# Attention projections as seven products of quarters, with the key weights applied to the queries

**Trace summary.** The page is one execution under the profiler, slowest core; times in us unless marked ns, Lnnn a source line. Parts: engine busy times, 40 slices in busy tenths (PEclk is TensorE's granted clock), DMA queues, the critical chain, the costliest instruction groups (busy, mean ns, idle before and its releaser), DMA issues.

```text
span 1156.5 us, 18353 instructions; the slowest of 8 cores (1151.0 to 1156.5 us)
## 1 busy us (share of the span) xinstructions
PE 1142.9 (99%) x6138; PEld 599.4 (52%) x6138; DVE 609.2 (53%) x907; ACT 448.1 (39%) x737; POOL 275.7 (24%) x354
## 2 busy tenths in 40 slices
PE   8999999999999999999999999999999999999996
PEld 3444444444444455454454557888874444444442
DVE  3545555633343142454432457876666675576865
ACT  4443333432232021223211334666564443336664
POOL 0000000000000011122111234533223333279882
PEclk9999999999999999999999999999999999999999
DMA  7455366653153152456546665776436654566662
GB/s 190 138 178 166 108 200 200 200 173 101 49 160 119 28 95 75 119 170 163 146 116 169 174 187 147 226 213 198 144 122 188 192 167 135 174 227 231 224 219 91
DMA packets 141932, 182.77 MB, mean 158 GB/s; under 512 B 44048, under 2 KB 95504, under 8 KB 141840
## 3 DMA queue, kind: packets, MB, share of 16 engines
q1 hardware_dynamic: 134512, 155.92, 45.0%
q0 software_dynamic: 7328, 25.69, 7.6%
HBM read 108.18 MB, written 64.49 MB: 149 GB/s over the span
## 4 chain that ended last, share of the span: by engine, by line
PE 98%; DVE 1%; DMA 1%; issue 0%; ACT 0%; DVEq 0%; POOLq 0%; ACTq 0%
PE ps L736 27%; PE ps L737 27%; PE ps L738 27%; PE ps L905 3%; PE ps L904 3%; PE ps L903 3%; PE ps L906 3%; PE ps L907 3%; PE ps L902 3%; PE ps L825 1%; DMA STG<-x 1%; PE ps L750 0%; PE ps L755 0%; PE ps L754 0%; DVE X L1194 0%
## 5 line engine op out<-in xcount | busy, mean ns | idle before, releaser
L669 POOL TENSOR_TENSOR SU<-TP 128x256 f32<-128x256 f32 x48 | 42.4, 883 | 184.3 <-DVE TP L1084 136.0
L1143 DVE TENSOR_TENSOR OUT<-SN,ps 128x512 f32<-128x512 f32 x94 | 63.9, 680 | 35.6 <-PE ps L738 34.6
L637 POOL DMA_DIRECT2D Z<-xtok x16 | 8.8, 553 | 289.2 <-PE ps L738 288.3
L1143 DVE TENSOR_TENSOR SN<-SN,ps 128x512 f32<-128x512 f32 x72 | 49.2, 683 | 37.9 <-PE ps L738 37.0
L706 POOL DMA_DIRECT2D x1t<-XTS x32 | 24.4, 764 | 173.2 <-ACT XTS L1349 173.2
L1333 ACT ACTIVATE PROB<-ps,NEGM 128x512 f32<-128x512 f32 (+3 forms) x36 | 22.6, 633 | 104.0 <-DVE NEGM L1036 104.0
L1349 ACT COPY XTS<-ps 128x512 f32<-128x512 f32 x32 | 18.4, 585 | 112.6 <-PE ps L825 112.6
L1068 DVE SCALAR_TENSOR_TENSOR Z<-ps,RZ,Z 128x512 f32<-128x512 f32 x16 | 12.0, 749 | 73.8 <-PE ps L907 72.9
L1455 ACT ACTIVATE OUT<-OUT 128x512 f32<-128x512 f32 x32 | 20.1, 627 | 65.0 <-DVE OUT L1143 64.9
L684 POOL TENSOR_TENSOR X<-X,RR 128x512 f32<-128x512 f32 x30 | 40.8, 1372 | 11.2 <-DVE RR L1185 11.1
L670 POOL TENSOR_TENSOR SU<-TP 128x256 f32<-128x256 f32 x48 | 41.4, 862 | 6.9
(11 more groups left out here) (449 smaller groups left out, 3504.6 us busy)
## 6 DMA issues: line engine op xcount, KB each, us to landing
STG<-x1t SPq DMA_DIRECT2D x64, 256.5 KB, 4.2
STG<-x SPq DMA_DIRECT2D x56, 256.0 KB, 4.8
WA<-wc SPq DMA_DIRECT2D x28, 512.0 KB, 6.0
Z<-xtok POOLq DMA_DIRECT2D x16, 512.0 KB, 4.5
x<-Z POOLq DMA_DIRECT2D x16, 512.0 KB, 4.2
x1t<-XTS POOLq DMA_DIRECT2D x32, 256.0 KB, 2.8
ka<-OUT SPq DMA_DIRECT2D x32, 256.0 KB, 3.4
r<-OUT SPq DMA_DIRECT2D x32, 256.0 KB, 2.6
```

The lines of the kernel that those rows point to most:

```text
L669: step(gp.tensor_tensor(s1, a21, a22, op=ALU.add))
L1143: ve.tensor_tensor(out, a, ps, op=ALU.add).then_inc(count, 1)
```

**Timings so far.**

| | before |
|---|---|
| time, median of 3 runs | 1157.32 us (1156.48 to 1157.44) |
| span of the profiled execution, slowest core | 1156.5 us |
| spans of the 8 cores | 1151.0 to 1156.5 us |
| PE busy | 1142.9 us (99%), 6138 matmuls |
| DVE busy | 609.2 us (53%) |
| ACT busy | 448.1 us (39%) |
| POOL busy | 275.7 us (24%) |
| PE share of the chain that ended last | 98% |
| DMA moved | 182.77 MB, mean 158 GB/s |

**Task.**

```python
def attn(x, W):                       # x [2048, 1024] per core, W [2048, 1024]
    kv = x @ W.T
    K, V = kv[:, :1024], kv[:, 1024:]
    scores = x @ K.T + causal_mask    # no scale, no query weights
    return x + softmax(scores) @ V

def ffn(x, W_r, W_k, W_v, mu_r, mu_k):
    x_prev = shift_by_one_token(x)
    xr = mu_r * x + (1 - mu_r) * x_prev
    xk = mu_k * x + (1 - mu_k) * x_prev
    return sigmoid(xr @ W_r.T) * (relu(xk @ W_k.T) ** 2 @ W_v.T)

x = layernorm(x + attn(x, W))
y = layernorm(x + ffn(x, ...))
```

**Modification.** The scores x (x Wk^T)^T are computed as (x Wk) x^T: the key weights multiply the queries, and the plain input stands as keys. The projected queries (float32) are stored to DRAM and read back, split into high and low parts, as attention needs them. The first query block (512 tokens) is computed as before. The other three query blocks, and then all four value blocks, are computed as 14 half blocks of seven products of quarters. The input's quarter sums are made by GpSimd (two units by VectorE), the weights' sums by GpSimd, and their casts by ScalarE and VectorE. Value blocks 2 and 3 are spilled to DRAM as bf16 pairs and read back at the end of the projections. Ffn weight units 0 to 4 are prepared in the value half blocks, 5 to 11 during attention; four slots of the first ffn weight are loaded later than before.

The tensor program:

```diff
-        for ss in range(2, 16):
-            kind, h, tt = proj(ss)
-            for cc in range(NCH):
...
-                for j in range(4):
-                    if cc == 0:
-                        te.wait_ge(v_p, 4 * (ss - 2) + j + 1)
...
-                    mm = triple(PS[(ss % 2) * 4 + j], a, b, cc == 0, cc == NCH - 1)
+        x = XT[0]
...
+        for i, cc in enumerate(CC):
+            te.wait_ge(v_st, i + 1)
+            te.wait_ge(v_k, 2 * i + 1)
+            for j in range(8):
...
+                mm = triple(PS[j], wk_at(cc, j), (x[0][:, cc, :], x[1][:, cc, :]), i == 0, i == 7)
+                if i == 7:
+                    mm.then_inc(pe_p, 1)
+
+        def product_q(h, k):
+
+            t, u = hb_block(h), h % 2
+            what, w = PRODQ[k]
+            turn = 7 * h + ORDER_P.index(k)
+            ps = qbank(h, k)
+            if turn < 8:
+                te.wait_ge(a_p, turn + 1)
+            else:
+                old = turn - 8
+                q_read(te.wait_ge, old // 7, ORDER_P[old % 7])
+            if h == 0 and k == 6:
+                te.wait_ge(v_t, 4)
...
+            for e in range(2 if h < 6 else 1):
+                for p in range(4):
+                    if u == 0 and e == 0:
+                        if h < 6 and k in (1, 2):
+                            te.wait_ge(v_st, plain(N[f"x{2 * h + p}"][0] + k - 1))
+                        elif k == 6 and h not in (6, 8):
+                            te.wait_ge(v_sl, 4 * (h // 2 if h < 6 else h // 2 - 2) + p + 1)
+                    a = operand(t, p, what)
+                    if h < 6:
+                        c = slice((2 * u + e) * 128, (2 * u + e + 1) * 128)
+                        mm = triple(ps[:, e * 256:(e + 1) * 256], (slot[:, 0, p, c], slot[:, 1, p, c]), a,
+                                    e + p == 0, e + p == 4)
                     else:
+                        c = slice(u * 128, (u + 1) * 128)
+                        mm = triple(ps, (a[0][:, c], a[1][:, c]), (slot[:, 0, p, :], slot[:, 1, p, :]), p == 0, p == 3)
+            mm.then_inc(pe_q[k], 1)
+
+        for h in range(14):
+            for k in ORDER_P:
+                product_q(h, k)
```

ScalarE's program at the start (`high_s` casts an input unit's quarter sums; `store_first` on SP stores each `QOUT`):

```diff
+        for i in range(8):
+            high_st(i, i + 1)
+            high_k(2 * i)
+            high_k(2 * i + 1)
+            if i in (3, 5, 7):
+                high_t((i - 3) // 2)
+        high_x(0)
+        high_x(1)
+        high_t(3)
+        high_x(2)
+        high_x(3)
+        high_s(0)
+        high_s(1)
+        for j in range(8):
+            sc.wait_ge(pe_p, j + 1)
+            if j > 2:
+                sc.wait_ge(st_q[j % 3], 16 * (j // 3))
+            sc.copy(QOUT[j % 3], PS[j]).then_inc(a_p, 1)
+        high_s(2)
+        high_s(3)
+        for h in range(14):
...
+            copy_qu1(h)
```

VectorE's program for the half blocks, and its new work in attention:

```diff
+        for h in range(14):
...
+            q_sum(h, 0)
+            qu2(h)
+            if len(xi) > 0:
+                low_s(xi[0])
+            low_v(h, 0)
+            if h in UNIT_IN:
+                low_unit_plain(UNIT_IN[h])
+            qu3(h)
...
+            q_sum(h, 1)
+            qu4(h)
...
+            q_sum(h, 2)
+            if h in UNIT_IN:
+                low_t(8 + UNIT_IN[h])
+            low_v(h, 2)
+            q_sum(h, 3)
+            low_v(h, 3)
         low_st(*N["xq0"])
...
+            if q in UNIT_A:
+                low_t(8 + UNIT_A[q])
+            if q in UNIT_B:
+                low_unit_plain(UNIT_B[q])
```

GpSimd's quarter sums:

```diff
+        def t_sums(t):
...
+            b11, b12, b21, b22 = pieces(t)
+            step(gp.tensor_tensor(b11, b12, b11, op=ALU.subtract))
+            step(gp.tensor_tensor(b12, b22, b12, op=ALU.subtract))
+            step(gp.tensor_tensor(b22, b22, b11, op=ALU.subtract))
+            gp.tensor_tensor(b21, b21, b22, op=ALU.subtract).then_inc(g_t, 1)
+
+        def x_sums(i):
...
+            step(gp.tensor_tensor(a22, a21, a22, op=ALU.add))
+            step(gp.tensor_tensor(a21, a11, a21, op=ALU.subtract))
+            step(gp.tensor_tensor(a11, a22, a11, op=ALU.subtract))
+            gp.tensor_tensor(a12, a12, a11, op=ALU.subtract).then_inc(g_xs, 1)
+
+        for t in range(4):
+            t_sums(t)
+        x_sums(0)
+        x_sums(1)
```

More of the change, by code:

```diff
@@ L217, in build_program @@
     unit(0)
     unit(1)
[L219 to L228, removed]
+    x_unit(12)
+    x_unit(13)
+    unit(2)
@@ L229, in build_program @@
+    x_unit(14)
+    x_unit(15)
+    unit(3)
+    for i in range(16, 20):
+        x_unit(i)
+    unit(4)
+    add("xq3", [xs(q_d, 3, cc, XQ[3]) for cc in range(NCH)])
+    add("xq0", [xs(q_d, 0, cc, XQ[0]) for cc in range(NCH)])
+    add("xq2", [xs(q_d, 2, cc, XQ[2]) for cc in range(NCH)])
+    add("xq1a", [xs(q_d, 1, cc, XQ[1]) for cc in range(4)])
+    add("xq1b", [xs(q_d, 1, cc, XQ[1]) for cc in range(4, 8)])
     for x in range(32):
         mixed(x)
-    PLACE, NTH, OLD, last = [], [], [], {}
+    RINGS = [("x_0", (0, 1, 2, 3, 4, 5, 6, 7, 8)), ("wvp", (0, 1, 2, 3, 4)), ("u0", (0, 1, 2, 3, 4, 9, 10, 11, 12)),
+             ("x16", (0, 1, 2, 3, 4)), ("m0", (0, 1, 2, 3))]
@@ L240, in build_program @@
         last[i] = n
+        times[ring_sem(i)] = times.get(ring_sem(i), 0) + 1
+        NTH.append(times[ring_sem(i)])
     def landed(wait, n):
[L243 to L245 removed]
+        wait(ld_st[ring_sem(PLACE[n])], 16 * NTH[n])
+    n_plain = list(itertools.accumulate(1 if c[0] in ("st", "x") else 0 for c in CH))
     def plain(n):
@@ new lines, in turned_into, with k_sem @@
+    def turned_into(t):
+        p = t % 4
+        if t < 4:
+            return [(WQ[m][:, 0, p, :], WQ[m][:, 1, p, :]) for m in (3, 4, 5, 6)]
+        if t < 8:
+            a, b = UOV[p % 2]
+            return [(a[:, 0, :], a[:, 1, :]), (WY[4][:, 0, p, :], WY[4][:, 1, p, :]),
+                    (WY[5][:, 0, p, :], WY[5][:, 1, p, :]), (b[:, 0, :], b[:, 1, :])]
+        h, l = UO_T[uo_at(t - 8)]
+        return [(h[:, m, :], l[:, m, :]) for m in range(4)]
+    def k_sem(n):
+        return n if n < 2 else n // 2 + 1
@@ new lines, in q_read, with q_quarter, v_into @@
+    def q_read(wait, h, k):
+        if k == 1:
+            wait(aq_u1, h + 1)
+        elif k in (6, 7, 5):
+            wait(vq_u[{6: 2, 7: 3, 5: 4}[k]], h + 1)
+        else:
+            wait(vq_c[{2: 11, 4: 21, 3: 12}[k]], h + 1)
+    def q_quarter(h, e):
+        i, j, _ = QUARTERS[e]
+        return i, j, h % 2, 11 + 10 * i + j
+    def v_into(h, e):
+        i, j, u, _ = q_quarter(h, e)
+        t = hb_block(h)
+        if t > 1:
+            b = HL[e % 2]
+            return b[:, 0, :], b[:, 1, :]
+        c = slice(j * 512, (j + 1) * 512)
+        return tuple(x[:, 2 * i + u, c] for x in V[t])
@@ L433, in load, with loads, load_k @@
-            if OLD[n] is not None and CH[OLD[n]][0] == "w" and OLD[n] + 1 == N[f"u{CH[OLD[n]][2]}"][1]:
-                store_unit(CH[OLD[n]][2])
+            sy.dma_start(out=dst, in_=CH[n][1]).then_inc(ld_st[ring_sem(PLACE[n])], 16)
+        def loads(name, a=0, b=None):
+            n0, n1 = N[name]
+            for n in range(n0 + a, n1 if b is None else n0 + b):
+                load(n)
+        def load_k(n):
+            cc, h = CC[n // 2], n % 2
+            sy.dma_start(out=WKS[n], in_=wk_d[cc * 128:(cc + 1) * 128, h * 512:(h + 1) * 512]).then_inc(ld_k[k_sem(n)], 16)
@@ L495, in store_rows @@
                 sy.dma_start(out=y_d[t:t + 128, c], in_=X1[g % NROW][:, c]).then_inc(st_y[g % NROW], 16)
-        for n in range(12):
-            load(n)
+        for i in range(8):
+            loads("x_0", i, i + 1)
+            load_k(2 * i)
+            load_k(2 * i + 1)
         sy.dma_start(out=IDN, in_=ident_d).then_inc(ld_c, 16)
@@ L502, in sync_program @@
         sy.dma_start(out=MUK, in_=muk_d).then_inc(ld_c, 16)
-        for n in range(12, N["xq2"][0] + 5):
-            load(n)
+        for i in range(4):
+            loads(f"x{i}")
+        load_wv(0)
+        for j in range(4):
+            store_first(j)
+        load_wv(1)
+        for j in range(4, 8):
+            store_first(j)
+        loads("x4")
+        loads("x5")
+        for h in range(4):
+            if h == 2:
+                loads("x10")
+            store_q(h, 0)
+            if h < 2:
+                loads(f"x{6 + 2 * h}")
+            elif h == 2:
+                loads("x11")
+            else:
+                loads("wv3", 0, 3)
+            store_q(h, 1)
+            if h < 2:
+                loads(f"x{7 + 2 * h}")
+            elif h == 3:
+                loads("wv3", 3, 4)
+            store_q(h, 2)
+            if h == 2:
+                loads("wv2")
+            else:
+                store_uov(h if h < 2 else 2)
+            store_q(h, 3)
@@ new lines, in sync_program @@
+        store_q(4, 0)
+        store_q(4, 1)
+        store_uov(3)
+        loads("wvp", 0, 5)
+        store_q(4, 2)
+        store_q(4, 3)
+        loads("wvp", 5, 8)
+        store_q(5, 0)
+        sy.wait_ge(st_wy, 128)
+        load_wy(0)
+        loads("wvp", 8, 10)
+        store_q(5, 1)
```

(127 more changed lines are left out.)

637 lines of the change are left out of this document (411 added, 226 removed).

**Predicted.** The prediction took TensorE, busy for 99% of the span, to bound the kernel: 1157.3 - 34.9 (matmuls saved) + 9 (start) + 2 (turns) = 1133.4 us. It predicted 1133 us, range 1122 to 1147 us.

**Outcome.** Run time went up by 10.7%.

The kernel became slower: 1285.95 us (median of 4 runs, 1270.95 to 1303.42) where it took 1157.32 us. The run of 1303.42 us was a slow one (four cores of one die had a clock of 0.91 to 0.92 where the others had 0.95); the other three, 1270.95 to 1287.49 us, give a ratio of 1.107 with a 95% interval of 1.103 to 1.110. The profiled execution is the fastest of them, 1270.95 us.

What follows compares the result with a forecast made beforehand.

Steps and rivals of the forecast that it cites:

- The matmuls saved, 34.9 us: Projections: matmuls fall from 329.6 us to 294.7 us, which takes 34.9 us off the path.
- The start, 9 us: Start of projections: about 2 us idle for first banks behind GpSimd's sums, about 7 us for casts behind eight copies.
- Later VectorE has at most some 14 us of work in a half block of 18 us, ... and eight banks give it slack: Half blocks after the start: VectorE has time to spare, so little loss expected there; no term in the sum.
- The turns into attention and into the ffn's weights ... may cost 2 us: Passages from projections into attention and into the ffn's weights, which load late: 2 us of loss in the sum.
- The way to end slower: In-order lists lock step; 14 half blocks each wait about 3 us (42 us): about 1173 us; slower by over 0.2%: 0.06.

Runs made afterwards that it cites:

- the reordered kernel: Changed kernel with plain copies for transposing DMAs; in attention ScalarE casts unit sums earlier, SP's unit stores and loads go behind two probability DMAs: 1228.2 us.
- the kernel with the start reordered: Changed kernel with ScalarE's casts of the quarter sums of input units 2 and 3 after the third of its eight copies, not the eighth: 1285.5 us.

**Why the prediction was wrong.**

**The main cause.** The change also moved the preparation of the twelve ffn weight units (for each: load four pieces, cast three plain, sum on GpSimd, cast four sums, store all seven) out of a stretch where TensorE waited for none of it, into the value half blocks and chunks 11 to 6 of attention, where the same in-order lists carry what TensorE needs next. With the units left out altogether the kernel took 1165.9 us (1271.0 us for the changed kernel's profiled execution): the value half blocks fell from 190.9 to 148.9 us and attention with its end from 545.2 to 480.7 us, 106.5 us together. The change loses 142 us against its own matmuls, so three quarters of the loss are the units. That kernel is still no faster than the one before (its cores take 1154.3 us on average, before 1153.1 us): the rest of the loss, most of it at the start, eats up the whole saving.

**How a unit stops TensorE.** The chain of waits of the changed kernel, about one chunk late in attention (core 0; start us, us, what; `WS` are the pieces of a unit, `UOT1` its cast sums, `PH` the probabilities, `PT` the same transposed, `SPq` a DMA being issued by SP):

```profile
744.99 1.27 POOL WS L1025
746.34 0.63 ACT UOT1H L1741
747.06 0.47 DVE UOT1L L1333
...
748.87 0.69 DVE UOT1L L1333
749.64 0.36 SPq L577
750.04 0.57 SPq L577
750.71 1.14 SPq L603
751.95 1.19 SPq L603
753.18 0.48 SPq L657
753.71 0.67 SPq L657
754.53 7.39 DMA PT<-PH
762.01 0.52 ACT PH L1876
...
763.10 0.74 DVE Z L1520
```

ScalarE and VectorE cast the unit's sums (`UOT1`), and only then SP, which waits for them, issues their stores (L577), two loads of ffn input (L603) and two of ffn weights (L657), for 4.9 us. The DMA of the next probabilities comes last and lands 7.4 us later. Until it has landed the one buffer of probabilities (`PH`) is not free; ScalarE stands for it, VectorE stands for ScalarE (11.1 us), and the rows of the last chunk (`Z`) stay in the PSUM banks that TensorE wants (10.5 us). Before, the loads stood at the same place, but no store that waits for casts did, and SP was done with them 7.6 us before it issued the next probabilities:

```profile
652.40 1.38 SPq L432 DMA_DIRECT2D STG<-x1t  x2
653.83 1.37 SPq L438 DMA_DIRECT2D WA<-wc  x2
662.77 7.26 SPq L512 DMA_TRANSPOSE PT<-PH  x2
```

The longest of these waits, 20.7 us on core 0 and 20 to 23 us on every core, is the last unit's. Behind its stores SP waits until they have landed, loads two weight slots that need them, and only then issues the probabilities:

```profile
781.53 8.59 DMA wc<-UOT1L
...
792.63 7.95 DMA PT<-PH
```

A kernel with all the same work, in which ScalarE casts earlier and SP issues a unit's stores and loads (and waits for the last unit's stores) behind the next two DMAs of probabilities, gained 34.6 us of the 69 us there. That is the part shown to be order alone (it and its base had plain copies for the transposing DMAs, which by itself changed attention by 0.5 us). It also shows that DMA traffic is not what cost these 34.6 us, since all of it was kept. Leaving out the units' stores gave back 19 us, leaving out GpSimd's sums 4 us; moving ScalarE's and VectorE's casts behind the probabilities, and SP's stores with them, mostly moved the wait and gained 12 us. The other half is not shown to be order. The chain of the reordered kernel still has a unit's casts and sums ahead of the probabilities in VectorE's list, and VectorE, the busiest of the engines that serve TensorE, is busy for only 75.5 of 180 us in the changed kernel, so the amount of casts is not likely the rest; that was argued from rows and not tried.

Point by point:

- **The matmuls saved, 34.9 us: right.** 256 columns start 369 times in 40 us as before. With no units the value half blocks come within 4.7 us of their matmuls and attention within 5.2 us of what it took before; the cores average 1154.3 us, that is 1153.1 less 34.9, plus 25.8 us at the start, plus these 9.9 us.
- **The start, 9 us: right in mechanism, mis-sized.** The wait for the first bank and the one for the quarter sums of input unit 2 both came, as 12.2 and 8.0 us where I had 2 and 7; the other cores have 10.7 to 12.7 and 6.2 to 8.5 us. The changed kernel comes to the value half blocks 25.5 us later than its matmuls (27.6 us on core 0: the two waits, 2 us more of small ones, and an estimated 5.3 us of lower clock, summed over windows of 5 us). The sums behind the last cast weight took 16.9 to 18.9 us on the eight cores and not 12.5 us: on core 0 the four weight sums took 10.0 us where I had 5.5, the eight input sums 8.9 us where I had 7.0. The last cast came late besides, since VectorE's low casts of the weights took 1.04 us each where they took 0.69 us before. With ScalarE's casts of input units 2 and 3 moved forward the 8.0 us wait vanished and the value half blocks started no sooner, so it could not be had back alone.
- **"Later VectorE has at most some 14 us of work in a half block of 18 us, ... and eight banks give it slack": this step failed first.** It weighed busy time against time, took the banks as slack and put the loss at nothing. The value half blocks lost 46.7 us. The busy time was right, 12.7 us of VectorE in a value half block on core 0, but the half block took 23.9 us: VectorE's list stood 18.1 us in all for ScalarE's casts of units' plain pieces, and ScalarE's 16.1 us for the loads of those pieces and 11.0 us for their sums. 42.0 us went away with the units. Without the units' sums these blocks took 12.0 us less, without the stores 16.7 us less; which of the waits in the lists is worth what was not told apart further.
- **"The turns into attention and into the ffn's weights ... may cost 2 us": this step failed worst.** I priced only the turns. What the seven units prepared in attention put in front of the probabilities stood in no term of the sum, and attention with its end lost 69.7 us, 65.5 us of which went away with those units alone.
- **The way to end slower** was named as a lock step of the lists, with each of the 14 half blocks waiting 3 us for banks or quarter sums, 42 us together; slower at all had a chance of 6%. In kind it is what happened, and TensorE's waits there are for banks and quarter sums. That 42 us is near the 46.7 us is luck: eight value half blocks lost 5.8 us each, because of units that this forecast did not name. It left out attention, where the same rule cost more.
- **The clock.** TensorE's busy time fell by 7.1 us and not by 34.9 us. The difference of 27.8 us is matmuls at a lower granted clock next to the idle times (0.50, the level of 1.2 GHz, in the 20 us from 280 us on, 0.87 on average from 620 to 800 us), which the sum did not have at all: busy time times the missing share of the clock, summed over windows of 5 us of core 0, comes to an estimated 26.9 us, and to 0.0 us before. In this kernel an idle time cost more than itself.

**What to carry to other kernels.**

When TensorE is busy 99% of the time, side work that costs nothing may be free only because of where it stands in each engine's list. When a change moves such work, follow one unit through every in-order list it passes, the DMA issuer's too, and ask what TensorE needs that stands behind it. Shares of busy time do not show it: from 620 to 800 us, late in attention, every other engine was under half busy while TensorE idled 28% of the time. And an experiment that only reorders should be read at a mark well behind the changed stretch, since a wait that moved looks like a gain at a nearer one.

**What the runs showed of the hardware.**

VectorE slows down beside GpSimd, and GpSimd beside VectorE. Low casts of the weights on VectorE, from 20 to 45 us, in the kernel after (GpSimd busy for 14.0 us with its sums in the 20 us from 20 us on) and before (GpSimd idle in the same 20 us):

```profile
L1333 DVE SCALAR_TENSOR_TENSOR WQ<-WQ,WKS 128x512 bf16<-128x512 bf16 x21 | 20.6, 1037 | 0.0
```

```profile
L931 DVE SCALAR_TENSOR_TENSOR WKL<-WKH,STG 128x512 bf16<-128x512 bf16 x10 | 6.8, 691 | 6.1 <-ACT WKH L1257 6.1
```

The Trainium skill, page "SBUF — State Buffer", section "Who interferes with whom", says that a VectorE instruction with two SBUF inputs contends with a GpSimd instruction that reads SBUF. By that rule the longer 1037 ns are VectorE waiting for the port, and the trace agrees with it: in the changed kernel's core 0 six such casts took 8.0 us from 20.9 us on, beside GpSimd's sums, and six took 3.7 us from 42.6 us on. While VectorE went on without a gap, until 48.7 us, the sum that GpSimd began at 44.0 us took 5.8 us, the longest of its four (shortest, median and longest in ns):

```profile
L1022 POOL TENSOR_TENSOR WKS<-WKS,WKS x4: 1582/1587/5797, 15.4 to 44.0; 128x512 f32<-128x512 f32 x4
```

A third level of the clock appeared. In the kernel with the start reordered, core 0 had a granted clock of 0.80 from 120 to 200 us with TensorE busy throughout; the changed kernel's core 0 had 1.00 in the same window:

```profile
120.00:200.00 80.00, 80.00 (x604) 65.92 (x603) 45.58 (x65) 23.28 (x42) 25.61 (x25) 0.80 0.56 170
```

```profile
120.00:200.00 80.00, 78.69 (x668) 65.03 (x668) 47.87 (x69) 22.17 (x41) 26.61 (x26) 1.00 0.61 172
```

In windows of 20 us it was 0.77 to 0.81 from 60 to 220 us, between the levels of 1.2 and 2.4 GHz; it began at the idle time of the start (10.7 us) and was back at 1.00 from 230 us on with TensorE still busy for 9.95 of 10 us. It cost that core some 12 us on its way to the value half blocks, and core 1 was at 0.81 too. In the kernel with the units of attention left out, cores 2 to 5 were as late (203 to 206 us) and had 0.81 from 120 to 200 us, core 4 from 100 to 240 us, while cores 0, 1, 6 and 7 had 1.00. The Trainium skill, page "TensorE: Matmul & The Clock Gate", section "Seeing it yourself", tells of a peak-current limiter that takes a whole die to 13/16 of the clock once three of its cores run dense matmuls, and holds it there while the load lasts. The level agrees with these rows (0.81), the rest does not: before, all eight cores run dense matmuls at 0.995 or more; here two cores of each die were at 0.81 and the other two of the same die at 1.00; and the clock came back under load. What sets this level off is not shown by any run here.
